# Moving the routed experts ahead of 44 of the 64 shared-expert tiles, and joining those tiles with the final sums and norms

### What is the reference?

```python
scores = softmax(xf @ gate_w)
_, sel = top_k(scores + expert_bias[None, :], 2)
top_scores = take_along_axis(scores, sel, axis=1)
flat_sel = sel.reshape(-1)
counts = bincount(flat_sel, length=8)
order = argsort(flat_sel, stable=True)
token_idx = order // 2
routed_in = xf[token_idx] * top_scores.reshape(-1)[order][:, None]
h = silu(ragged_dot(routed_in, w1, counts)) * ragged_dot(routed_in, w3, counts)
routed_out = ragged_dot(h, w2, counts)
out = silu(xf @ sw1) * (xf @ sw3) @ sw2
out = out.at[token_idx].add(routed_out)
x = layernorm(x + out)
```

### What does the change do?

The shared expert is cut in two. Its first 20 tiles run before the routed experts, beside the scatter of the token lists, and go to `y_dram`; the other 44 run after the routed experts. In that last stage there are 64 jobs, one for each tile of the output: each of the 44 tiles is followed by its own job, and in 20 of the turns by the job of one of the 20 tiles kept in `y_dram`. A job gathers the two routed rows (GpSimd adds them), adds them to the shared sum, and normalises; `combine` is gone. The residual comes from the loaded tile of x itself, which has four buffers instead of two, so that x is no longer loaded a second time into the output buffer. `wbuf` has three places instead of two: the early stage loads the first two routed experts, and at the first tile of an expert the load of the next but one is issued; after the last routed expert's load the shared weights are loaded again. In the diff the matrix stages of the shared tiles, which are those of `expert_tiles`, and the removed functions are left out.

```diff
+            EARLY = 20
+            wbuf = sb(outer, "wbuf", [P, 3 * 2 * WW], f32r)
...
+                        e, m3, m6, third = (te[n][:, :, :] for n in ("e", "m3", "m6", "third"))
+                        then(v.tensor_scalar(m3, e, 3.0, -3.0, ALU.is_ge, ALU.mult))
+                        then(v.tensor_scalar(m6, e, 6.0, -3.0, ALU.is_ge, ALU.mult))
+                        then(v.tensor_tensor(third, m3, m6, ALU.add))
+                        then(v.tensor_tensor(third, third, e, ALU.add))
+                        then(v.tensor_scalar(m3, third, 2.0, -3.0, ALU.is_ge, ALU.mult))
+                        then(v.tensor_tensor(m3, m3, third, ALU.add))
+                        then(v.tensor_scalar(table[:, 0, :], m3[:, :, 0], 2.0 * WW, 2.0 * WW, ALU.mult, ALU.add))
                         then(v.tensor_scalar(table[:, 1, :], te["e"][:, :, 0], 32.0, 64.0, ALU.mult, ALU.add))
                         then(v.tensor_copy(table[:, 2, :], te["flag"][:, :, 0]))
-                        then(v.tensor_scalar(table[:, 3, :], te["e"][:, :, 0], float(WW), 2.0 * WW, ALU.mult, ALU.add))
-                        then(v.tensor_scalar(table[:, 4, :], half_i[:, :, 0], -2.0 * WW, 2.0 * WW,
-                                             ALU.mult, ALU.add))
-
-            def shared_expert():
+                        then(v.tensor_scalar(m3, e, float(WW), 3.0 * WW, ALU.mult, ALU.add))
+                        then(v.tensor_scalar(m6, m6, 3.0 * WW, None, ALU.mult))
+                        then(v.tensor_tensor(m3, m3, m6, ALU.add))
+                        then(v.tensor_copy(table[:, 3, :], m3[:, :, 0]))
+                        then(v.tensor_scalar(table[:, 4, :], third[:, :, 0], 2.0 * WW, None, ALU.mult))
+                        then(v.tensor_scalar(table[:, 5, :], te["e"][:, :, 0], 32.0, 96.0, ALU.mult, ALU.add))
...
+            def shared_stage(name, tiles, late):
...
+                n, base = len(tiles), 0
+                XR, YR, GR, OR = 4, 6, 3, 3
...
+                kept = list(range(EARLY)) if late else []
+                jobs, ends = [], []
+                for k in range(n):
+                    jobs.append((tiles[k], k))
+                    jobs += [(t, None) for t in kept[len(kept) * k // n:len(kept) * (k + 1) // n]]
+                    ends.append(len(jobs))
+                begins = [0] + ends[:-1]
+                own = begins
+                NJ = len(jobs)
...
+                    place = lambda k: (own[k] if late else k) % YR
...
+                        def load(k):
+                            if k >= XR:
+                                sp.wait_ge(s["y"], k - XR + 1)
+                            sp.dma_start(xin[:, k % XR, :], x1_dram[tiles[k] * P:(tiles[k] + 1) * P, :]
+                                         ).then_inc(s_ld[k % XR], 16)
+
+                        def load_kept(q):
+                            if q >= YR:
+                                sp.wait_ge(s_o, q - YR + 1)
+                            t = jobs[q][0]
+                            sp.dma_start(yb[:, q % YR, :], y_dram[t * P:(t + 1) * P, :]).then_inc(s_kept[q % YR], 16)
+
+                        def store(q):
+                            sp.wait_ge(s_o, q + 1)
+                            t = jobs[q][0]
+                            sp.dma_start(out[t * P:(t + 1) * P, :], o[:, q % OR, :]).then_inc(s_st[q % OR], 16)
+
+                        def keep(k):
+                            sp.wait_ge(s["y"], k + 1)
+                            sp.dma_start(y_dram[tiles[k] * P:(tiles[k] + 1) * P, :], yb[:, place(k), :]
+                                         ).then_inc(s_st[place(k)], 16)
+
+                        for k in range(XR):
+                            load(k)
+                        if late:
+                            for q in range(YR):
+                                if jobs[q][1] is None:
+                                    load_kept(q)
+                            for k in range(n):
+                                if k + XR < n:
+                                    load(k + XR)
+                                for q in range(begins[k], ends[k]):
+                                    store(q)
+                                    if q + YR < NJ and jobs[q + YR][1] is None:
+                                        load_kept(q + YR)
+                            for r in range(OR):
+                                sp.wait_ge(s_st[r], 16 * len(range(r, NJ, OR)))
+                        else:
+                            for w in (1, 2):
+
+                                sp.wait_ge(s_wl, 32 * w)
+                                for part in range(2):
+                                    sp.dma_start(wbuf[:, (2 * w + part) * WW:(2 * w + part + 1) * WW].bitcast(f32),
+                                                 w_dram[part, :, w * WW:(w + 1) * WW]).then_inc(s_wl, 16)
+                            for k in range(n):
...
+                        def gather(q):
+                            if q >= GR:
+                                pool.wait_ge(s_sum, q - GR + 1)
+                            for k, g in enumerate((g0, g1)):
                                 pool.indirect_dma_start(
-                                    list_dram, bass.IndirectOffsetOnAxis(ap=idx[:, n:n + 1], axis=0),
-                                    ent[:, 2 * n:2 * n + 2], None).then_inc(s_sc, 16)
-                            wait_alone(pool, s_sc, 256 * m + 256)
-                        pool.dma_start(rlist[:, :], list_dram.rearrange("(p t) e -> p (t e)", p=P)).then_inc(s_rl, 16)
-                        wait_alone(pool, s_rl, 16)
+                                    g[:, q % GR, :], None, r_dram,
+                                    bass.IndirectOffsetOnAxis(ap=pos[:, k, jobs[q][0]:jobs[q][0] + 1], axis=0)
+                                    ).then_inc(s_gt[q % GR], 16)
+
+                        def add_rows(q):
+                            pool.wait_ge(s_gt[q % GR], 32 * (q // GR) + 32)
+                            pool.tensor_tensor(g0[:, q % GR, :], g0[:, q % GR, :], g1[:, q % GR, :], ALU.add
+                                               ).then_inc(s_gs, 1)
+
+                        if late:
+                            for q in range(NJ + 1):
+                                if q < NJ:
+                                    gather(q)
+                                if q >= 1:
+                                    add_rows(q - 1)
...
+                        pe.wait_ge(s_wl, 320 if late else 32)
+                        turn_x(0)
+                        up(0)
+                        turn_x(1)
+                        turn_h(0)
+                        for k in range(1, n):
+                            up(k)
+                            if k + 1 < n:
+                                turn_x(k + 1)
+                            down(k - 1)
+                            turn_h(k)
+                        down(n - 1)
...
+                        def root(k):
+                            act.wait_ge(s_var, k + 1)
+                            m = ends[k] - begins[k]
+                            nc.scalar.activation(std[:, k % 2, 0:m], var[:, k % 2, 0:m], ACT.Sqrt).then_inc(s_std, 1)
...
+                        for k in range(1, n):
+                            silu(k)
+                            if k + 1 < n:
+                                split_x(k + 1)
+                            if late and k >= 2:
+                                root(k - 2)
+                            split_h(k)
+                        if late:
+                            root(n - 2)
...
+                        def add_x1(k):
+                            dve.wait_ge(s["dn"], k + 1)
+                            if not late and k >= YR:
+                                dve.wait_ge(s_st[place(k)], 16 * (k // YR))
+                            if late and own[k] >= YR:
+                                dve.wait_ge(s_o, own[k] - YR + 1)
+                            nc.vector.tensor_tensor(yb[:, place(k), :], psum[:, YB, :], xin[:, k % XR, :], ALU.add
+                                                    ).then_inc(s["y"], 1)
+
+                        def moments(k):
+                            for q in range(begins[k], ends[k]):
+                                r, m = q % YR, mv[:, k % 2, q - begins[k], :]
+                                if jobs[q][1] is None:
+                                    dve.wait_ge(s_kept[r], 16 * loads_into(q))
+                                else:
+                                    dve.wait_ge(s["y"], k + 1)
+                                dve.wait_ge(s_gs, q + 1)
+                                nc.vector.tensor_tensor(yb[:, r, :], yb[:, r, :], g0[:, q % GR, :], ALU.add
+                                                        ).then_inc(s_sum, 1)
+                                dve.wait_ge(s_sum, q + 1)
+                                nc.vector.bn_stats(stats[:, :], yb[:, r, :]).then_inc(s_ln, 1)
```

(212 more changed lines are left out.)

112 lines of the change are left out of this document (removed).

### What did one profiled run look like?

The page is one execution under the profiler, slowest core; times in us unless marked ns, Lnnn a source line. Parts: engine busy times, 40 slices in busy tenths (PEclk is TensorE's granted clock), DMA queues, the critical chain, the costliest instruction groups (busy, mean ns, idle before and its releaser), DMA issues. The chain is left out here.

```text
span 5171.4 us, 72477 instructions
## 1 busy us (share of the span) xinstructions
PE 4500.9 (87%) x23588; PEld 2952.7 (57%) x23589; DVE 2634.6 (51%) x4360; ACT 1858.0 (36%) x3446; POOL 1857.2 (36%) x1271
## 2 busy tenths in 40 slices
PE   6869999999999999999899688888999999998500
PEld 5654444444444444444355477776888878887500
DVE  4338877787768776877345522222222212221177
ACT  1215566556655665566511111111222222222100
POOL 0004566566756676566600161000111111111055
PEclk9879999999999999999999799999999999999755
DMA  4453122222223121211144422223111131112378
GB/s 165 167 153 77 59 69 64 73 75 65 71 63 83 59 77 53 73 59 54 57 163 168 166 77 78 79 79 116 57 61 57 61 142 57 61 57 101 155 256 268
DMA packets 253786, 500.74 MB, mean 97 GB/s; under 512 B 29533, under 2 KB 99038, under 8 KB 250926
## 3 DMA queue, kind: packets, MB, share of 16 engines
q1 hardware_dynamic: 200082, 340.75, 18.9%
q0 software_dynamic: 44320, 140.98, 10.3%
q10 hardware_dynamic: 9216, 16.78, 0.8%
HBM read 305.17 MB, written 192.72 MB: 96 GB/s over the span
## 5 line engine op out<-in xcount | busy, mean ns | idle before, releaser
L654 DVE TENSOR_REDUCE mparts<-psum 128x1 f32<-128x512 f32 (+2 forms) x2176 | 1372.2, 682 | 485.6 <-PE psum L538 296.1
L429 POOL TENSOR_TENSOR both<-probs 128x1024 f32<-128x1024 f32 x512 | 1224.6, 2413 | 784.7 <-ACT probs L604 721.9
L604 ACT ACTIVATE probs<-psum 128x512 f32<-128x512 f32 x2176 | 1183.2, 600 | 780.3 <-PE psum L512 627.2
L538 PE MATMUL psum<-ks,qs 96*128 96x512 f32 (+2 forms) x2816 | 1000.9, 395 | 43.4 <-DVE mparts L654 25.4
L869 PE MATMUL psum<-wbuf,e_xh 128*128 (+1 forms) x3200 | 945.6, 377 | 106.6 <-issue 103.7
L512 PE MATMUL psum<-qs,ks 97*128 97x512 f32 x2176 | 927.2, 429 | 22.3 <-DMA qs<-mrow 16.7
L538 PEld LDWEIGHTS psum<-ks,qs 96*128 96x128 f32 x2816 | 516.8, 195 | 584.7 <-DVE mparts L654 371.0
L869 PEld LDWEIGHTS psum<-wbuf,e_xh 128*128 128x128 f32 x3200 | 602.7, 191 | 184.6 <-issue 132.9
L869 PE MATMUL psum<-wbuf,e_xl 128*128 (+1 forms) x1600 | 592.0, 370 | 0.0
L553 PE MATMUL psum<-probs,vs 128*32 128x512 f32 x4352 | 587.8, 613 | 0.0
L1259 POOL COPY idx<-rlist 128x1 int32 x136 | 25.1, 184 | 1485.0 <-PE psum L860 1014.7
(11 more groups left out here) (158 smaller groups left out, 4168.9 us busy)
## 6 DMA issues: line engine op xcount, KB each, us to landing
wbuf<-w_dram SPq DMA_DIRECT2D x18, 2816.0 KB, 13.6
qs<-q_dram POOLq DMA_DIRECT2D x96, 512.0 KB, 6.8
r_dram<-y SPq DMA_DIRECT2D x136, 256.0 KB, 2.0
raw<-in_w_all SPq DMA_DIRECT2D x64, 396.0 KB, 4.2
w_dram<-whi SPq DMA_DIRECT2D x64, 396.0 KB, 2.4
w_dram<-wlo SPq DMA_DIRECT2D x64, 396.0 KB, 3.2
xt<-in_x_t POOLq DMA_DIRECT2D x16, 1024.0 KB, 7.2
q_dram<-qhi SPq DMA_DIRECT2D x64, 256.0 KB, 2.1
```

What stands on the lines that cost most here:

```text
L429: pool.tensor_tensor(both[:, k % 2, u:u + 2, :], probs[:, a % RING, u:u + 2, :], probs[:, b % RING, u:u + 2, :], ALU.add).then_inc(s_both, 1)
L538: mm = nc.tensor.matmul(psum[:, bank, i * w:(i + 1) * w], qs[r][0:SR, h + i, cols], ks[batch(g) % 2][0:SR, k:k + w], start=(i == 0 or not ...
L604: nc.scalar.activation(probs[:, p % RING, u, :], psum[:, score_bank(n), :], ACT.Exp, scale=SCALE).then_inc(s_ex, 1)
L654: nc.vector.reduce_max(mparts[:, g % MB, h:h + n, c], psum[:, max_bank(m), :].rearrange("p (h w) -> p h w", w=w), axis=AX.X).then_inc(s_re ...
```

### How fast was the old version?

| | before |
|---|---|
| median of 3 runs | 5170.39 us (5163.52 to 5171.06) |
| profiled execution: own time, span | 5173.09 us, 5171.4 us |
| TensorE matmuls busy | 4500.9 us (87%) |
| VectorE busy | 2634.6 us (51%) |
| ScalarE busy | 1858.0 us (36%) |
| GpSimd busy | 1857.2 us (36%) |
| memory traffic | read 305.17 MB, written 192.72 MB |

### What happened to the run time?

The kernel now needs 7.3% less time.

The changed kernel takes 4787.69 us (median of 4, 4783.62 to 4804.2) against 5170.73 us: a ratio of 0.927, 95% interval 0.9252 to 0.9288. That is 383 us less; 338 were forecast (4832 us), and the time lies 2 us under the lower end of the range, 4790. The profiled execution after was the longest of the four (4804.2 us, span 4802.5 us), so that the traces differ by 369 us and not by 383. Its first attention matmul started 9 us later than before, at 390.6 against 381.3 us. The change doesn't touch the stages up to there, but the traces of the two other kernels built on the changed one show the same delay (390.8 and 390.1 us), and those of the two built on the kernel before don't (382.7 and 382.0). So the 9 us go with the changed kernel; their cause is open.

A forecast was written before the change was run, and what follows sets the result against it. TensorE was taken to bound the expert stages, with combine alone afterwards for about 254 us, limited by transfers and VectorE. The sum was 5170 - 244 - 55 - 65 + 26 = 4832 us, range 4790 to 4890 us.

The forecast's parts named there:

- the sums and norms: Combine stage after the last matmul, about 254 us: its work fits beside TensorE, 10 us kept for last jobs; gain 244 us.
- a job's work on VectorE: Joined last stage: each of 64 jobs takes about 2.1 us of VectorE, with the row addition on GpSimd.
- The strongest way to slower: Joined stage: in-order gathers and table loads on VectorE and ScalarE hold the matrix chain, near 5200 us; slower 0.03.
- The mis-sized term: Shared-expert tiles: 1.0 us less for each of 20 and 0.8 for each of 44; gain 55 us.
- starts and waits: One more stage start, about 12 us; early stage waiting for the scatter or x behind two weight loads, 10 us.
- the floor: Routed expert tiles, 8.9 us each, as the comparison for shared tiles of 9.9 us.
- the table loads: Joined stage: ScalarE's switches between Silu and Sqrt, 1.28 us a load, leave 0.8 instead of 1.0 us gain per tile.
- the tile before: Shared tile in the kernel before the change: 9.9 us, from 222 TensorE instructions at 44 per tile.
- the wait for x: Shared tiles: 53 us over 46 tiles, to be removed by four buffers and no second load of x.
- The weights: Routed stage: 105 us idle before the up products; 65 us back with two experts ahead, several short experts still outrunning loads.
- The added parts: Costs added by the change: stage start 12 us, early-stage waiting 10 us, table lengthening 4 us; 26 us in the sum.
- the longer tables: Tables that become longer with the change, place in the kernel not given: 4 us added.

### Why was the prediction right in direction and mechanism, and 44 us short?

**The main cause: the sums and norms moved beside the matmuls.** Before, 254 us of them followed the last matmul; after, 9.6 us do. With only this join undone, and order, weight places and buffers kept, the kernel took 5038.5 us instead of 4787.7. The prediction set 254 us less 10 for the last jobs: 244, against 245 in the traces and 251 by that run. It set a job's work on VectorE too low, at 2.1 us: its own 3.1 less the 0.69 of the row addition is 2.4. That made no difference, since VectorE worked 146 us of 200 beside the matmuls.

**The strongest way to slower did not come.** It was feared that gathers and table loads, standing in order on VectorE, GpSimd and ScalarE, would hold the matrix chain, up to 5200 us. A tile takes 8.49 us with its jobs, and 8.49 in the run with the join undone. The 83 table loads of 1283 ns go where ScalarE would have waited for TensorE anyway, as one turn of its timeline in the changed kernel shows (start, length, and in brackets the idle time before):

```profile
4500.82 0.60 ACT L1354 ACTIVATE e_hh<-psum 112x512 fp32r<-112x512 f32 x1 [1.08 <-PE psum L1313]
4501.43 1.28 ACT L1345 ACT_TABLE_LOAD   x1
4505.68 0.54 ACT L1345 ACTIVATE e_g<-psum 128x448 f32<-128x448 f32 x1 [2.96 <-PE psum L1305]
4506.12 0.59 ACT L1349 ACTIVATE e_xh<-psum 128x512 fp32r<-128x512 f32 x1
4506.73 1.28 ACT L1360 ACT_TABLE_LOAD   x1
4508.02 0.20 ACT L1360 ACTIVATE e_std<-e_var 128x2 f32<-128x2 f32 x1
4509.30 0.60 ACT L1354 ACTIVATE e_hh<-psum 112x512 fp32r<-112x512 f32 x1 [1.08 <-PE psum L1313]
```

The load for Silu is done 2.96 us before TensorE's product is there, and the one for Sqrt, with the Sqrt behind it, 1.08 us before the turned hidden tile. The load does not wait for the product that its function needs: it stands ahead of that wait. The Trainium skill, in ScalarE: Activation LUTs, section What ACT_TABLE_LOAD costs, gives 1283 ns for the load, as here, and a drain of about 1380 ns with every switch to another set, which the trace does not show: the Sqrt starts about 10 ns after its load has ended, and each load about 20 ns after the operation before it, in every turn from 4440 us on.

**The mis-sized term: the shared tiles.** The prediction took 1.0 us off each of 20 tiles and 0.8 off each of 44, 55 us. Measured was 1.58 us a tile (10.07 to 8.49), 101 us over 64 tiles. Starts and ends of the stages take back 25 of them: the shared stages shrank by 76 us in the traces, where 55 less the 22 set for starts and waits is 33. That difference of 43 us is nearly all of the error of 45. In the traces no other term was off by more than 4 us; 9 us more were lost ahead of attention, and the traces show 14 us less of a gain than the medians do. Three readings made the term too small. The first was the floor, 26 us: the routed tile of 8.9 us was taken for the time that TensorE needs, but a routed turn has a pause of its own. From the turn of the hidden tile to the next up products it takes 0.71 us on average (55 turns from 3645 us on), and a late shared turn 0.36; that is 0.36 of the 0.41 us between 8.9 and 8.49. In every second routed turn 0.29 us of it is displayed as idle time, in which TensorE waits for nothing that the profile shows; why the pause is there is open. One routed turn of the kernel before, and a late one of the kernel after:

```profile
3902.60 0.60 PE L876 MATMUL psum<-ident,e_h 128*112 128x128 f32 x4
3903.49 0.68 PE L869 MATMUL psum<-wbuf,e_xh 128*128 x2 [0.29 <-issue]
...
4602.02 0.60 PE L1313 MATMUL psum<-ident,e_h 128*112 128x128 f32 x4
4602.38 0.64 PE L1305 MATMUL psum<-wbuf,e_xh 128*128 128x448 f32 x2
```

The second was to charge the table loads 0.2 us for each late tile, 9 us, without looking for ScalarE's slack. The third was the tile before, 11 us: it was read as 9.9 us from the matmuls counted in one window of 50 us, and the starts of 43 turns give 10.07.

The cause that the prediction named, the wait for x, held: with nothing changed but the place of the second load of x in the queue, loops kept, the old kernel fell by 87 us to 5073.6 and its tile to 8.61 us. The trace of the kernel before displayed 53.1 us of wait for x in 43 shared tiles, 1.23 us each (the prediction put them on 46), where removing it gave 1.46: a stall cost TensorE 0.2 us more than the idle time displayed. The Trainium skill says, in Perfetto Trace Analysis, section Tensor Engine Instruction (MATMUL, LD_WEIGHTS), that a matmul's end in the profile is estimated from its size; that fits, since an idle time counted from such an end begins late, but no run here separates it from an emptied pipeline.

**The weights: right.** 65 us were set for three places, 61 came: the routed stage fell from 1313 to 1252 us, the waits for weights from 83.8 us in five places to 21.5 in three. Three experts in a row were still shorter than a load, as forecast. With the three places alone in the old kernel the time fell by 44 us (38 to 55): the routed stage gained 61 there too, but the second expert's load at the start held back x, and the shared stage grew by 12. The changed kernel has the same two loads, but four tiles of x ahead of them.

**The added parts: right in sum, for another reason in part.** Of the 22 us set for stage starts and for waits of the early stage, 25 came over the 16 that the kernel before spent at the ends of its shared stage. The early stage took 196.9 us for 20 tiles, 27 more than 20 tiles at 8.49 us. Only 3 of them lie at its beginning, where two loads of weights could hold back x; 24 lie at its end. There the scatter of the token lists was issued until 3142 us, after the last early matmul, and TensorE stood idle for 16.0 us ahead of the first routed tile. Before, with the scatter long done, that gap was 8.5 us, so the scatter cost about 7 us. The first routed turn of the kernel before, and then the last scatter and the first routed turn of the kernel after:

```profile
3604.20 1.12 PE L860 MATMUL psum<-ident,xin 128*128 128x128 f32 x4 [8.46 <-DMA xin<-x_dram,idx]
...
3141.32 0.95 POOL L1281 DMA_INDIRECT list_dram<-e_ent,e_idx  x1 [0.31 <-issue]
...
3153.49 1.12 PE L859 MATMUL psum<-ident,xin 128*128 128x128 f32 x4 [15.96 <-DMA xin<-x_dram,idx]
```

The late stage took 387.2 us, 14 more than 44 such tiles: 6 until its first turn, and the rest in its last tile, which has no next tile beside it. For the longer tables 4 us were set, and 4 remain of the 13 us ahead of the first shared tile.

### What carries over to other kernels?

A last stage without matmuls is worth nearly its whole length when its work fits beside a stage that TensorE bounds; add up each engine's time per turn against the turn of TensorE, and look for the gaps into which in-order work such as a table load falls. For the time that a tile can reach, take the matmul starts within one undisturbed turn, not another stage's average, which has stalls of its own. A queue that waits for one transfer to complete before it issues the next delays all that stands behind it: issuing one load of x a tile later was worth 87 us here.

### What did the runs show of the hardware that was not expected?

A VectorE operation on two numbers per partition took 1060 ns on average in the changed kernel, where GpSimd does the row addition, and 255 ns when that addition ran on VectorE. On one number per partition it took 154 ns in both. The groups in the changed kernel, and then with the row addition on VectorE:

```profile
L1420 DVE TENSOR_SCALAR e_var<-e_mv 128x2 f32<-128x2 f32 x20 | 21.2, 1060 | 0.7
...
L1420 DVE TENSOR_SCALAR e_var<-e_mv 128x1 f32<-128x1 f32 x24 | 3.7, 154 | 0.8
```

```profile
L1415 DVE TENSOR_SCALAR e_var<-e_mv 128x2 f32<-128x2 f32 x20 | 5.1, 255 | 0.7
...
L1415 DVE TENSOR_SCALAR e_var<-e_mv 128x1 f32<-128x1 f32 x24 | 3.7, 154 | 0.8
```

In one turn of the changed kernel the addition on GpSimd ran from 4505.91 to 4507.21 us and the small operation from 4506.15 to 4507.24: it ended with the addition. So it did in 19 of the 20 cases, 34 to 40 ns after it; the twentieth had no addition beside it and took 171 ns. Of the 24 operations on one number only one ran beside an addition, and it was not held. The Trainium skill describes such a lock in SBUF — State Buffer, section Who interferes with whom: VectorE in a mode that uses two ports and GpSimd exclude each other for a whole instruction. The trace agrees in that the operation lasts until the addition's end; that it ran in such a mode no trace shows. The waits took 16 us of VectorE's time over the stage, 9 of them between 4500 and 4700 us. They are most of the reason why moving the addition, 23 us of work in that window, raised VectorE's busy time there by only 12 us. TensorE had no idle time there in either kernel.
